# Attention's side work as one list of items, two matmuls a tile, with A's power iteration first

**Profiler page.** The page is one execution under the profiler, slowest core; times in us unless marked ns, Lnnn a source line. Parts: engine busy times, 40 slices in busy tenths (PEclk is TensorE's granted clock), DMA queues, the critical chain, the costliest instruction groups (busy, mean ns, idle before and its releaser), DMA issues.

```text
span 2957.2 us, 44855 instructions; the slowest of 8 cores (2943.4 to 2957.2 us)
## 1 busy us (share of the span) xinstructions
PE 2314.3 (78%) x14272; PEld 1097.9 (37%) x14448; DVE 1536.4 (52%) x3075; ACT 1734.7 (59%) x2010; POOL 231.0 (8%) x263
## 2 busy tenths in 40 slices
PE   1555699999888898988898884687888778888884
PEld 1322122222222222322232221465665566555552
DVE  3343399998656553332333323655555412666665
ACT  2323399999866676767776763566666502444442
POOL 2121200000000000000000000111111000110100
PEclk9776799999999998999999996898999888888885
DMA  8511500000100010000000015333333260434432
GB/s 154 124 43 36 86 1 1 1 1 1 29 1 1 1 29 2 1 29 1 29 29 1 29 36 107 96 91 101 93 95 100 72 186 16 125 100 120 101 114 72
DMA packets 60489, 166.66 MB, mean 56 GB/s; under 512 B 11367, under 2 KB 12392, under 8 KB 60264
## 3 DMA queue, kind: packets, MB, share of 16 engines
q0 software_dynamic: 31216, 68.60, 13.0%
q1 hardware_dynamic: 29048, 95.18, 9.0%
HBM read 144.28 MB, written 44.04 MB: 64 GB/s over the span
## 4 chain that ended last, share of the span: by engine, by line
PE 54%; DVE 22%; issue 13%; ACT 7%; DMA 2%; DVEq 1%; POOL 0%; ACTq 0%; another core or an unknown queue 0%; SPq 0%; POOLq 0%
PE psA L652 8%; PE psB L622 8%; PE psB L664 6%; PE psB L663 6%; PE psB L601 5%; PE psB L1367 4%; PE psA L1675 3%; PE psA L412 3%; DVE SCR L735 2%; DVE SCR L734 2%; DVE BIG L1297 2%; PE psB L1650 2%; DVE SCR L1130 2%; DVE SCR L1301 1%; DMA SCR<-x 1%
## 5 line engine op out<-in xcount | busy, mean ns | idle before, releaser
L701 ACT ACTIVATE BIG<-psA,negC 128x1024 bf16<-128x1024 f32 x1024 | 1099.4, 1121 | 382.0 <-PE psA L652 381.3
L652 PE MATMUL psA<-BIG,WA 64*128 64x512 bf16 x2048 | 406.2, 392 | 17.8 <-ACT BIG L701 1.6
L663 PE MATMUL psB<-BIG,WA 128*128 128x512 bf16 x970 | 378.2, 390 | 28.0 <-DVE SCR L732 27.0
L664 PE MATMUL psB<-BIG,WA 128*128 128x512 bf16 x1006 | 389.5, 387 | 5.8 <-issue 3.1
L652 PEld LDWEIGHTS psA<-BIG,WA 64*128 64x128 bf16 x2048 | 103.9, 93 | 470.5 <-issue 470.5
L1039 ACT ACTIVATE SCB<-SCR 128x1024 bf16<-128x1024 f32 x96 | 101.2, 1054 | 148.8 <-DVE SCR L1130 102.0
L1658 ACT ACTIVATE WA<-psB,isig 128x512 bf16<-128x512 f32 x64 | 43.7, 683 | 230.3 <-PE psB L1650 230.3
L622 PE MATMUL psB<-BIG 128*128 128x512 bf16 x499 | 146.3, 395 | 33.7 <-DVE SCB L790 13.6
L622 PE MATMUL psB<-SCB,SCR 128*128 128x512 bf16 x495 | 145.6, 396 | 30.9 <-DVE BIG L790 25.2
L663 PEld LDWEIGHTS psB<-BIG,WA 128*128 128x128 bf16 x1024 | 101.6, 99 | 167.4 <-issue 100.8
L1367 PE MATMUL psB<-BIG 128*128 128x256 bf16 x1024 | 151.2, 312 | 14.4 <-ACT BIG L1433 14.3
(11 more groups left out here) (249 smaller groups left out, 3400.9 us busy)
## 6 DMA issues: line engine op xcount, KB each, us to landing
SCR<-x SPq DMA_DIRECT2D x64, 512.0 KB, 4.3
SCR<-bet POOLq DMA_DIRECT2D x64, 512.0 KB, 6.5
xres<-SCR SPq DMA_DIRECT2D x32, 512.0 KB, 2.6
SCR<-xres SPq DMA_DIRECT2D x32, 512.0 KB, 4.0
xout<-SCR SPq DMA_DIRECT2D x32, 512.0 KB, 2.8
m_d<-BIG SPq DMA_DIRECT2D x3, 2048.0 KB, 7.5
BIG<-m_d POOLq DMA_DIRECT2D x3, 2048.0 KB, 11.1
BIG<-wq POOLq DMA_DIRECT2D x4, 1024.0 KB, 35.0
```

What stands on the lines that cost most here:

```text
L652: ins = t.matmul(psA[:, (n % 2) * 1024 + a * 512:(n % 2) * 1024 + (a + 1) * 512], latT[a * 64:(a + 1) * 64, kt * 128:(kt + 1) * 128], qTp[ ...
L663: t.matmul(psB[:, 0:512], LAv[:, kt, 64:192], p[:, 0:512], start=(kt == 0), stop=(kt == NKT - 1))
L664: t.matmul(psB[:, 512:1024], LAv[:, kt, 0:128], p[:, 512:1024], start=(kt == 0), stop=(kt == NKT - 1)).then_inc(S["at_pv"], 1)
L701: s.activation(PT[:, (n % 4) * 1024:(n % 4 + 1) * 1024], psA[:, (n % 2) * 1024:(n % 2 + 1) * 1024], AF.Exp, bias=negC[:, n // NKT:n // NKT ...
```

**Starting point.**

- time, median of 3 runs: 2954.86 us
- time of the profiled execution: 2958.77 us
- its span, slowest core: 2957.2 us
- attention, from the first side matmul to its end: about 343 to 1783 us
- TensorE busy, whole span: 78%
- ScalarE busy, whole span: 59%
- VectorE busy, whole span: 52%
- one reciprocal 64x512 on VectorE: 3.35 us
- one eviction 128x512 from psB on VectorE: 0.69 us
- one dot product on VectorE: 1.22 us busy, one every 1.15 us
- TensorE, 600 to 700 us: 93.0 us busy, granted clock 1.00
- TensorE, 900 to 1000 us: 82.7 us busy, granted clock 0.91
- TensorE's waits for VectorE before side matmuls, in all: 104.9 us

**Computes.**

```python
kv_latent = x @ Wkv_down.T                      # rank 64
k = kv_latent @ Wk_up.T; v = kv_latent @ Wv_up.T
attn = softmax(q k^T / 16); x = x + (attn v) @ Wo.T
x = x + ffn(layernorm(x))
# recurrence, on layernorm(x):
for W in (W_A, W_B, W_C):                       # 1024 x 1024 each
    10 times: v = W.T u / |.| ; u = W v / |.|
    v = W.T u / |.| ; sigma = u (W v) ; W = W / sigma
h = h @ A.T + x_t @ B.T                         # over 4096 tokens
x = x + h @ C.T
x = x + ffn(layernorm(x))
```

**Patch.** The side work becomes one list `IT` of items, each in one half of `FB` in turn, with two matmuls of an item in a tile (four for the transposes). One pair of semaphores, `fb_p` and `fb_v`, orders them. A round of power iteration is two items of 8 matmuls, one for each half of the columns. A iterates alone first, every 22 tiles, from tile 20 to 254, with a few units of level 0 between its rounds; then B, then C, every 31 and 30 tiles, with the other units between. B and C share one buffer. Level 0 is no longer scaled, level 1 is scaled by the fourth power of 1/sigma. The eight groups of matmuls that form `WVO`, which ran between the projections and attention, become the first eight items. The reciprocals of a strip become eight of 64x128, and they and the two products are spread over tiles 2 to 20 of the next strip. The strip's copy comes ahead of a side eviction of the same tile. A square root on GpSimd before attention becomes a logarithm and an exponential on ScalarE. The loads of W_A, its transpose and W_B are issued right after the projections.

```diff
-        SLOTS_SP = [(k, w) for k in range(NIT) for w in range(2)] + [(k, 2) for k in range(NIT)]
-        SLOT_N = [32 * k + 1 + 11 * w for k in range(NIT) for w in range(2)] + [352 + 22 * k for k in range(NIT)]
+        SLOTS_SP = [(k, w) for w in range(3) for k in range(NIT)]
+        A_AT, A_STEP = 20, 22
+        SIG_AT = 254
+        BC_AT = [264 + 31 * k for k in range(NIT)] + [626 + 30 * k for k in range(NIT)]
...
+        def item_tiles(kind, a):
+            if kind in "gn":
+                return 1
+            return 2 if kind == "v" or (kind == "u" and a % 24 >= 16) else 4
...
+        E_OF = {i[0] + item_tiles(i[1], i[2]) + 1: x for x, i in enumerate(IT) if i[1] != "n"}
+        V_AT = [IT[X_OF["s", i, 1]][0] + 5 for i in range(NSLOT)]
+        D_OF = {V_AT[i] + 1 + c: (i, c) for i in range(NSLOT) if SLOTS_SP[i][0] < NIT - 1 for c in range(8)}
+        N_OF = {NKT * (s + 1) + 2 + 2 * j: (s, j) for s in range(NST) for j in range(10)}
+        assert IT[-1][0] <= NTL + 8 and XU_LAST < NX
...
+        def pe_item(t, x, q):
+            kind, a, h = IT[x][1:]
+            if q == 0 and x >= 2:
+                t.wait_ge(S["fb_v"], x - 1)
...
-                if slot is not None:
-                    for _ in range(1 if slot < 2 * NIT else 2):
-                        pe_spec(t, slot, sq)
...
-                if unit is not None:
-                    for _ in range(3 if uq < 6 else 2):
-                        pe_unit(t, unit, uq)
...
+                if x is not None:
+                    for _ in range(4 if IT[x][1] == "u" and IT[x][2] % 24 >= 16 else 2):
+                        if x is not None and pe_item(t, x, q):
+                            x = None
+                        q += 1
...
-            v.reciprocal(ORC[0:64, 0:512], OC[64:128, 0:512]).then_inc(S["at_ov"], 1)
-            v.reciprocal(ORC[64:128, 0:512], OC[0:64, 512:1024]).then_inc(S["at_ov"], 1)
...
+            if j < 8:
+                a, c = j // 4, (j % 4) * 128
+                v.reciprocal(ORC[a * 64:(a + 1) * 64, c:c + 128],
+                             OC[64 - a * 64:128 - a * 64, a * 512 + c:a * 512 + c + 128]).then_inc(S["at_ov"], 1)
...
         def dve_attn(v):
-            for n in range(NST * NKT + 8):
+            for n in range(NTL + 24):
+                if n and n % NKT == 0 and n <= NTL:
+                    dve_out(v, n // NKT - 1)
                 if n in E_OF:
-                    dve_unit(v, E_OF[n])
-                if n and n % NKT == 0:
-                    dve_evac(v, n // NKT - 1)
...
+                    dve_item(v, E_OF[n])
+                if n in N_OF:
+                    dve_norm(v, *N_OF[n])
```

More of the change, by code:

```diff
@@ L20 @@
     "ar_ld at_e at_oc at_ov at_pv at_s bd_g bd_p bd_r bd_v cn_g cp_p cp_v cst_pool cst_sp ct_ld "
-    "cw_ld cw_p di_ld di_p gb_ld ge_a h0_g isq_v ks_ld0 ks_ld1 ks_ld2 ks_ld3 ks_ld4 ks_p ks_v kv_ld "
-    "l1_ap l1_b l1_nb l1_r l1_st l1_te l1_tp la_a la_g la_v lb_g lb_v lc_a lc_g lc_v lt_p lt_v m_v "
-    "oh_p oh_v oo_v p1_a p1_p pm_p pr_a pr_p pr_v pw_p pw_st pw_v rs_be0 rs_be1 rs_be2 rs_be3 rs_be4 "
+    "cw_ld cw_p di_ld di_p fb_p fb_v gb_ld ge_a h0_g isq_v ks_ld0 ks_ld1 ks_ld2 ks_ld3 ks_ld4 ks_p "
+    "ks_v kv_ld l1_ap l1_b l1_nb l1_r l1_st l1_te l1_tp la_a la_g la_v lb_g lb_v lc_a lc_g lc_v lt_p "
+    "lt_v m_v oh_p oh_v oo_v p1_a p1_p pm_p pr_a pr_p pr_v pw_st rs_be0 rs_be1 rs_be2 rs_be3 rs_be4 "
     "rs_be5 rs_ld0 rs_ld1 rs_ld2 rs_ld3 rs_ld4 rs_ld5 rs_st0 rs_st1 rs_st2 rs_st3 rs_st4 rs_st5 rt_v "
[L25 to L28, removed]
+    "sc_p sc_v set_g set_p set_v sg_g sg_v sn_ld0 sn_ld1 sn_ld2 sp_i sp_j sp_rn sp_u0 sp_u1 sp_u2 "
+    "sp_us sp_uu sq_a sq_p sq_v st_a st_p t1_ld t3_a t3_p tc_a th_a tr_a tr_p wb_ld wk_ld wo_p wo_w "
+    "wq_a wq_ld0 wq_ld1 wq_ld2 wq_ld3 wq_p wv_ld x2_v xb_a xb_p xn_ld0 xn_ld1 xn_ld2 xn_ld3 xn_ld4 "
+    "y_v z_v "
 ).split()
@@ L87, in build_nc @@
         isg2 = isig[:, 6:7]
+        isg4 = isig[:, 7:8]
         uf = [sbt(f"uf{w}", [128, 8]) for w in range(3)]
@@ L318, in pool_front @@
             g.memset(ub[1], 0.03125).then_inc(S["sp_i"], 1)
-            g.wait_ge(S["vo_p"], 8)
+            g.dma_start(out=f8(WN[0]), in_=dram8(I["wa"])).then_inc(S["sn_ld0"], 16)
+            g.dma_start(out=f8(WN[1]), in_=dram8(I["waT"])).then_inc(S["t1_ld"], 16)
+            g.dma_start(out=f8(WN[2]), in_=dram8(I["wb"])).then_inc(S["sn_ld1"], 16)
+            g.wait_ge(S["fb_p"], 8)
             g.memset(ub[2], 0.03125).then_inc(S["sp_i"], 1)
-            for w in range(3):
-                g.dma_start(out=f8(WN[w]), in_=dram8(I[WNAMES[w]])).then_inc(S[f"sn_ld{w}"], 16)
         def dve_stats(v, j):
@@ L480, in pe_front @@
                     pe_proj(t, PROJ[j])
[L482 to L496, removed]
         def dve_front(v):
@@ L509, in dve_front @@
             v.tensor_scalar(negC[:], negC[:], lmx[:, 8:9], None, ALU.mult).then_inc(S["bd_v"], 1)
-            v.wait_ge(S["bd_r"], 1)
+            v.wait_ge(S["bd_r"], 2)
             v.tensor_scalar(negC[:], negC[:], -0.0625 * 1.01, -1.0, ALU.mult, ALU.add).then_inc(S["bd_v"], 1)
-            for g in range(8):
-                v.wait_ge(S["vo_p"], g + 1)
-                v.tensor_copy(WVO[:, g * 512:(g + 1) * 512], psB[:, (g % 2) * 512:(g % 2 + 1) * 512]).then_inc(S["vo_v"], 1)
         def act_front(s):
@@ L534, in build_nc @@
         NST = 32
+        NTL = NST * NKT
         NIT = 11
-        WNAMES = ("wa", "wb", "wc")
+        NOV = 10
         WN = [BIG1[:, w * 8192:(w + 1) * 8192] for w in range(3)]
+        WSP = [WN[0], WN[2], WN[2]]
         PT = BIG1[:, 24576:28672]
@@ L558, in build_nc @@
         NUNIT = 24 * NLEV - 8
[L560 to L566, removed]
-            return out
-        UNIT_N = unit_starts()
-        UNIT_OF = {n: u for u, n in enumerate(UNIT_N)}
-        POW_ST = {3: m16_d, 4: m32_d, 5: m64_d, 6: m128_d, 7: m256_d}
+        POW_ST = {3: m16_d, 4: m32_d, 5: m64_d, 6: m128_d, 7: m256_d}
@@ new lines, in item_tiles, with items, put @@
+        def item_tiles(kind, a):
+            if kind in "gn":
+                return 1
+            return 2 if kind == "v" or (kind == "u" and a % 24 >= 16) else 4
+        def items():
+            out = [(1 + 2 * g, "v", g, 0) for g in range(8)]
+            free, u, bc, g1 = 17, 0, 0, False
+            def put(n, kind, a, h=0):
+                out.append((n, kind, a, h))
+                return n + item_tiles(kind, a)
+            sums = 0
+            while u < NUNIT or bc < 2 * NIT or sums < NST:
+                n = free
+                k = (n - A_AT) // A_STEP
+                if False:
+                    free = put(n, "n", sums)
+                    sums += 1
+                elif n >= A_AT and k < NIT and ("s", k) not in [(i[1], i[2]) for i in out]:
+                    free = put(put(n, "s", k, 0), "s", k, 1)
+                elif n < SIG_AT:
+                    if u < 24 and n >= A_AT + A_STEP and (n + 4 - A_AT) // A_STEP == k:
+                        free = put(n, "u", u)
+                        u += 1
+                    else:
+                        free = n + 1
+                elif not g1:
+                    free = put(n, "g", 0)
+                    g1 = True
+                    free += 6
+                elif bc < 2 * NIT and n >= BC_AT[bc]:
+                    free = put(put(n, "s", NIT + bc, 0), "s", NIT + bc, 1)
+                    bc += 1
+                elif bc == NIT and ("g", 1) not in [(i[1], i[2]) for i in out] and n >= BC_AT[NIT - 1] + 16:
+                    free = put(n, "g", 1)
+                elif u < NUNIT:
+                    if u % 24 == 0 and free == out[-1][0] + item_tiles(*out[-1][1:3]) and out[-1][1] == "u":
+                        n += 2
+                    free = put(n, "u", u)
+                    u += 1
+                else:
+                    free = n + 1
+                    sums = NST
+            return out
@@ new lines, in build_nc @@
+        IT = items()
+        NX = len(IT)
+        X_OF = {i[1:]: x for x, i in enumerate(IT)}
+        XU_LAST = X_OF["u", NUNIT - 1, 0]
+        IT_OF = {i[0]: x for x, i in enumerate(IT)}
+        E_OF = {i[0] + item_tiles(i[1], i[2]) + 1: x for x, i in enumerate(IT) if i[1] != "n"}
+        V_AT = [IT[X_OF["s", i, 1]][0] + 5 for i in range(NSLOT)]
+        D_OF = {V_AT[i] + 1 + c: (i, c) for i in range(NSLOT) if SLOTS_SP[i][0] < NIT - 1 for c in range(8)}
+        U_OF = {V_AT[i] + (10 if SLOTS_SP[i][0] < NIT - 1 else 1): i for i in range(NSLOT)}
@@ L573, in lev_in @@
+        G_OF = {IT[X_OF["g", w, 0]][0] + 5: w for w in range(2)}
+        N_OF = {NKT * (s + 1) + 2 + 2 * j: (s, j) for s in range(NST) for j in range(10)}
+        assert IT[-1][0] <= NTL + 8 and XU_LAST < NX
         def lev_in(l):
@@ L577, in lev_out @@
             return (XP[2], XP[3]) if l % 2 == 0 else (XP[0], XP[1])
[L579 to L597, removed]
-                else:
[L599 to L637, removed]
+        def fb(x):
```

(221 more changed lines are left out.)

26 lines of the change are left out of this document (3 added, 23 removed).

**Forecast.** TensorE bounds attention's tiles with side matmuls, ScalarE those without. Tiles 30, waits 80, W_A load 14 and front 8, less 12 for the store, make 120 us, of which 113 taken: 2842 us, range 2805 to 2885 us.

**Outcome.** The kernel now needs 4.6% less time.

The changed kernel takes 2819.66 us against 2954.86 us, a ratio of 0.9541 (95% interval 0.9513 to 0.9568): 135 us less. The forecast was 2842 us, in the range 2805 to 2885 us. All ratios here compare undisturbed runs, and a time given beside one is the ratio times 2954.86 us.

The account below looks back on a forecast made before the run.

Parts of the forecast that it names:

- the largest term, the waits: TensorE's waits for VectorE before side matmuls in attention: of 105 us, 25 are left, giving 80 us.
- the balance, 30 us: Attention's tiles: 1312 us before, 1282 us after with 792 tiles of six matmuls, 30 less.
- TensorE bounds the tiles with side work: Attention tiles: seven matmuls take 1.51 us, six 1.29 us; with none from the side, ScalarE bounds at 1.04 us.
- The transposes: Attention tiles with transposes: 168 at an estimated 1.16 us before, 112 at an estimated 1.2 us after.
- those at strip ends: TensorE's waits for VectorE at strip ends in attention: the 27 us stay.
- Its tile counts at its own prices: Attention before: 176 six-matmul tiles, 128 units, 44 eights, 168 transposes, some 250 light; after: 792 sixes, 112 transposes, 120 light.
- Moving the `WVO` matmuls behind the start of attention: Front before attention: moving the eight WVO groups off it removes an estimated 8 us.
- The early load of W_A: Start of attention: loading W_A early, first used at tile 20, removes the 14 us wait.
- The last power is stored as attention ends: End of attention: the last power is now stored there, giving back an estimated 12 us.
- The case for 2975 us: Attention: dot products ahead of evictions and copies cost some 4 us in each of 33 rounds, clock falling; slower 0.03.
- 7 for caution: Whole sum: of 120 us only 113 are taken, since the two estimates for transposes are loose.

**Why the prediction was right, and which terms of it were not.**

The main cause of the gain: VectorE no longer runs a strip's two reciprocals and two products as one block of 8.1 us ahead of the evictions that TensorE waits for. In the old kernel a side item of TensorE needed its half of psB back about 4.3 us after it was full, and the block kept VectorE from it. With nothing changed in the old kernel but this block cut in ten and spread over the next strip, in the strips behind A's and B's power iterations, it took 2833 us instead of 2955 us. With the block put back into the new kernel and nothing else undone, it took 2914 us instead of 2820 us. Both ways the block is worth about 100 us, 121 in the old kernel and 95 in the new.

The prediction gave 2842 us for a measured 2820 us. Its mechanism for the largest term, the waits, was right; that the total came so near is in part luck, since a missing gain (the clock, about 31 us) and a gain that hardly came (the balance, 30 us) cancel. Point by point:

- *TensorE bounds the tiles with side work, at 0.215 us a matmul, and ScalarE the light ones, at 1.04 us.* Right but for two sizes. The six-matmul tile takes 1.29 us in both kernels. The transposes were the estimated part, and they were estimated too high: about 1.02 us a tile for the old form, not 1.16, and 1.09 us for the new one, not 1.2. The light tiles take 1.00 us, not 1.04: five exponentials in 5.22 us, divided by five, have the last one's full length in them.
- *TensorE's waits for VectorE before side matmuls fall from 105 to 25 us, those at strip ends stay at 27 us.* Right: 23.6 us and 26 us on core 0. The reason given, that pieces fit between evictions, held, with one condition that the prediction did not name: VectorE must have room in the strip. With the pieces spread in every strip of the old kernel, its copies at strip ends cost TensorE 51 us instead of 14 us while A and B iterated together, and the kernel took 2894 us. In the new kernel A iterates alone, and the pieces are spread in every strip at no such cost (26 us for all copies); no run undid that order alone.
- *Balanced tiles (two side matmuls in every tile instead of three or none) save 30 us.* Mis-sized. Its tile counts at its own prices, added up again with the 252 light tiles that 1024 leave, give 1310 and 1281 us, 29 apart; with the measured transposes they differ by 18 us, and with light tiles at 1.00 us, of which the old kernel has 132 more, by 13 us. Going back to three matmuls a tile in the new list costs 21 us, 8 of them in waits. But the whole new list with the block left in (2914 us) is only 41 us faster than the old kernel, and that holds the shorter front and the early load as well. With the spread in both, attention takes 1341.6 us with the old list and 1339.2 us with the new, on core 1. The first still has a wait of 13.0 us for W_A in it, the second has 12.9 us more of side waits (23.4 against 10.5 us), and the two cancel. So about 2 us are left for the new list, with the 32 matmuls that form `WVO` in it, where the count, which has them too, gives 13. Where the other 11 us stay was not located.
- *The clock.* This term was missing from the sum, which counted a wait as its own length; the prediction had a falling clock only in its case for a slower kernel. Behind a long wait TensorE ran at half its clock for some us. On core 1 of the old kernel, one wait of 8.15 us, the time of the wait, the stretch behind it, and the one after, by windows:

```profile
1343.50:1351.20 7.70, 0.00 (x0) 0.00 (x0) 7.44 (x5) 0.90 (x1) 0.00 (x0) 0.61 0.00 0
1351.20:1355.50 4.30, 4.22 (x11) 1.26 (x12) 0.00 (x0) 1.11 (x1) 0.00 (x0) 0.51 0.00 0
1355.50:1365.00 9.50, 9.50 (x46) 3.04 (x44) 1.38 (x2) 6.69 (x6) 0.00 (x0) 1.00 0.00 1
```

  The granted clock behind the wait is 0.51 for 4.3 us, and two matmuls start 0.43 us apart instead of 0.215. That is 2.1 us lost behind this wait. From 800 us on there were sixteen waits of 3.3 us and more; in the six us behind each the mean granted clock was 0.51 to 0.74, and six us times one minus that clock, added over the sixteen, is 36 us. With the spread in the late strips of the old kernel, which leaves one such wait, of 4.7 us, attention became shorter by 31 us more than the waits themselves, and TensorE's busy time for the same matmuls fell by 31 us, from 1297.1 to 1266.3 us. The Trainium skill, page "TensorE: Matmul & The Clock Gate", section "HAM oscillation — how this bites in real kernels", prices it as the time at the low rate times (1 - 1.2/2.4); by that rule the 4.3 us cost an estimated 2.15 us, and the trace agrees with its 2.1 us.
- *Moving the `WVO` matmuls behind the start of attention gives an estimated 8 us.* The first exponential started 7 to 14 us earlier on the cores (14.2 us on core 0, 11.2 us on core 1). The prediction counted the eight matmul groups and left out the 5.46 us square root on GpSimd that became a logarithm and an exponential on ScalarE: VectorE's instruction after it, and then the copies of `WVO`, waited for it in order.
- *The early load of W_A removes 14 us.* Right: the wait for it, 14.4 us on core 0 and 12.6 us on core 1, is gone.
- *The last power is stored as attention ends, which gives back 12 us.* It gave back nothing: from the first output-projection matmul to the end, core 1 takes 1162.5 us after and 1162.6 us before. The premise was wrong: the last store starts about as early as it did. On core 0, before and then after, it was issued at these times and landed some 8 us later, while the output projection began at 1794.6 and at 1650.4 us:

```profile
1762.79 0.36 SPq L839 DMA_DIRECT2D m_d<-BIG  x1
...
1609.96 0.36 SPq L867 DMA_DIRECT2D m_d<-BIG  x1
```

- *The case for 2975 us: dot products hold up evictions and copies, at 4 us in each of the 33 rounds.* It did not come about: all waits before side matmuls are 23.6 us, the largest group of them 8.2 us, and those for a strip's copy 26 us, as before.

So the total came out 22 us lower than forecast. On core 1, whose span fell by 138 us, the parts are 81 us of waits, about 31 us of clock, 13 us of load, 11 us of front and about 2 us of list. The forecast had 80, nothing, 14, 8 and 30, less 12 for the store and 7 for caution. The parts of the front and the load are read from the traces alone; no run undid them.

**What to carry to other kernels.**

Where one engine evicts for another, what counts is the longest unbroken stretch of other work in the evicting engine's order against the time until the buffer is wanted: in the new kernel ten pieces in one block cost as much as four (2922 and 2914 us, against 2820 us spread out), and the ten spread out gave 121 us in a kernel whose list was left alone. Spread only where that engine has room, for the pieces push back what stands behind them; with VectorE at 35 us of work in a strip of some 37 us, the spread cost 37 us in new waits. And do not count a long wait of TensorE as its length alone: the sixteen here of 3.3 us and more cost an estimated two us each on top, at the lower clock (31 to 36 us over sixteen).

**What the runs showed of the hardware that was not expected.**

- Eight reciprocals of 64x128 in a row take 6.80 us (0.85 us each), the two of 64x512 take 6.7 us: the cut costs nearly nothing. Between other work one takes 0.95 us.
- A square root of 128x32 by GpSimd's power took 5.46 us, while ScalarE's logarithm and exponential took 0.32 and 0.23 us on the same data, 1.5 us with the steps around them.
- The half clock sets in during a long wait and outlasts it: 0.61 on average within the wait of 8.15 us, 0.51 in the 4.3 us behind it. Shorter waits went either way. After one of 2.55 us on core 0 of the old kernel, which ended at 1263.85 us, the clock was 1.00 in the 2.2 us behind it; after another of 2.55 us, on core 1, which ended at 1695.30 us, it was 1.00 for 1.4 us and then 0.51 for 3.4 us. In the new kernel a wait of 1.45 us that ended at 596.09 us on core 1 had a clock of 0.50 in the 3.4 us behind it.
- VectorE kept to its order in every row read: on core 0 of the old kernel it finished a strip's reciprocals and products at 1262.98 us and only then, at 1263.01 us, began two evictions of `FB` in a row, while TensorE had waited 2.55 us for them. The Trainium skill, page "PSUM — Partial Sum Buffer", section "Engine vs sequencer instructions", says that ScalarE's, VectorE's and GpSimd's queues are strictly first in, first out; the traces agree: such waits of TensorE added up to 104.9 us in the kernel before.
